# Softmax sums of the cross attention: quarters of tokens in rows, a smaller reciprocal, shuffles, and no unread products

**Profile.** How to read it: one execution, slowest core, us unless ns; L and a number is a source line. 1 busy time by engine, 2 the same in 40 slices (tenths; PEclk the granted TensorE clock), 3 DMA queues, 4 the chain that set the end, 5 groups by cost and what they waited for, 6 DMA issues and landing times.

```text
span 1364.6 us, 19112 instructions
## 1 busy us (share of the span) xinstructions
PE 1288.8 (94%) x7622; PEld 953.5 (70%) x7622; DVE 984.8 (72%) x1417; ACT 642.7 (47%) x942; POOL 139.4 (10%) x220
## 2 busy tenths in 40 slices
PE   8786868999899999999999999999999999999997
PEld 6453536667655555558888788888888888888886
DVE  7999997898799888848676655655646555555566
ACT  5787664346468877874433432322223223223233
POOL 5000003000524433310000000000000000000000
PEclk9898889999999999989999999999999999999999
DMA  5000001003612212203000011201101102010001
GB/s 140 1 1 0 0 1 35 1 1 133 200 49 70 60 52 55 59 29 109 16 1 16 16 55 41 72 21 39 47 9 47 39 16 70 16 39 16 0 16 47
DMA packets 40328, 55.78 MB, mean 41 GB/s; under 512 B 9552, under 2 KB 26624, under 8 KB 40240
## 3 DMA queue, kind: packets, MB, share of 16 engines
q1 hardware_dynamic: 35056, 43.67, 10.7%
q0 software_dynamic: 3648, 10.09, 2.5%
q10 hardware_dynamic: 1536, 0.81, 0.2%
HBM read 43.73 MB, written 10.55 MB: 40 GB/s over the span
## 4 chain that ended last, share of the span: by engine, by line
PE 52%; DVE 2%; ACT 0%; issue 0%; ACTq 0%; DVEq 0%
PE PS L2502 25%; PE PS L2515 24%; PE PS L2265 1%; PE PS L114 0%; PE PS L2528 0%; PE PS L2246 0%; PE PS L2279 0%; DVE OT_all L2663 0%; DVE r_st L2341 0%; DVE r_on L2358 0%; DVE r_on L2338 0%; PE PS L2540 0%; DVE X L2350 0%; DVE x_mid L2654 0%; ACT X L2624 0%
## 5 line engine op out<-in xcount | busy, mean ns | idle before, releaser
L2585 ACT ACTIVATE x_g<-PS,x_bias 128x512 f32<-128x512 f32 x256 | 175.8, 687 | 493.0 <-PE PS L2502 492.9
L2502 PE MATMUL PS<-x_h,x_w 128*128 128x512 f32 x1536 | 398.6, 395 | 0.0
L2515 PE MATMUL PS<-x_mid,x_w 128*128 128x512 f32 x1488 | 383.9, 393 | 1.1 <-DVE x_w L2237 1.1
L2502 PEld LDWEIGHTS PS<-x_h,x_w 128*128 128x128 f32 x1536 | 285.9, 188 | 64.7
L2515 PEld LDWEIGHTS PS<-x_mid,x_w 128*128 128x128 f32 x1488 | 279.6, 188 | 65.6 <-DVE x_w L2237 1.6
L2654 DVE CAST x_mid<-x_g 128x512 fp32r<-128x512 f32 x256 | 109.3, 427 | 268.0 <-ACT x_g L2585 267.7
L2104 DVE TENSOR_REDUCE a_M<-PS 128x2 f32<-128x1024 f32 (+1 forms) x144 | 173.1, 1223 | 24.6 <-PE PS L1801 18.5
L2656 DVE TENSOR_TENSOR x_mid<-x_g,x_mid 128x512 fp32r<-128x512 f32 x256 | 177.2, 692 | 8.8
L2042 ACT ACTIVATE f_parts<-PS 128x512 f32<-128x512 f32 x224 | 120.7, 601 | 36.5 <-PE PS L1855 24.9
L1878 PE MATMUL PS<-f_parts,aV 128*32 128x256 f32 (+1 forms) x960 | 75.1, 394 | 0.2 <-POOL f_parts L1689 0.2
L526 DVE TENSOR_TENSOR_SCAN qh<-decay,qh 128x1024 f32<-128x1024 f32 x32 | 73.0, 2282 | 0.0
(11 more groups left out here) (383 smaller groups left out, 1593.9 us busy)
## 6 DMA issues: line engine op xcount, KB each, us to landing
x_raw<-L_ffn_e_w SPq DMA_DIRECT2D x32, 512.0 KB, 3.8
qk_parts<-f_parts SPq DMA_DIRECT2D x16, 512.0 KB, 3.3
x_wb<-route_w POOLq DMA_DIRECT2D x31, 256.0 KB, 3.4
aQ<-qk_parts SPq DMA_DIRECT2D x96, 64.0 KB, 2.5
aK<-qk_parts SPq DMA_DIRECT2D x60, 64.0 KB, 2.7
X<-x SPq DMA_DIRECT2D x4, 512.0 KB, 7.5
aK<-qk_parts SPq DMA_DIRECT2D x36, 48.0 KB, 2.0
out<-X SPq DMA_DIRECT2D x3, 512.0 KB, 2.9
```

The costliest lines, as they stand in the source:

```text
L2502: last = e.matmul(PS[:, f % 2, :], w1[n % 2][u][:, kt, f * P:(f + 1) * P], self.rows(v, k)[:, kt, :], start=m == 0 and kt == 0, stop=m == ...
L2515: last = e.matmul(PS[:, 2 + 2 * (it % 2) + d, :], w2[n % 2][v][:, f, d * P:(d + 1) * P], mid[u][:, f % RM, :], start=f == 0 and m == 0, st ...
L2585: e.activation(g[s % RG][:, :], PS[:, f % 2, :], ACT.Gelu, bias=b1[:, n, f:f + 1]).then_inc(A.sem, 1)
```

**Old kernel.**

| what | value |
|---|---|
| median of three runs | 1365.08 us |
| profiled execution, span | 1364.6 us |
| TensorE matmul busy | 1288.8 us (94%) |
| VectorE busy | 984.8 us (72%) |
| ScalarE busy | 642.7 us (47%) |
| stretch 255 to 276 us, within the cross attention | TensorE 20.86 us of 21.00, VectorE 18.86 us |

**Reference program.**

```python
q = (x_q @ W_q.T).reshape(b, nq, H, HD)          # H = 16 heads, HD = 16
c_kv = x_kv @ W_kv_down.T
c_sel = c_kv[jnp.arange(b)[:, None, None], indices]   # 64 indices a token
kv = (c_sel @ W_kv_up.T).reshape(b, nq, K, 2, H, HD)
k = kv[:, :, :, 0]
v = kv[:, :, :, 1]
scores = jnp.einsum('bqhd,bqkhd->bqkh', q, k) * SCALE
attn = jax.nn.softmax(scores, axis=2)
out = jnp.einsum('bqkh,bqkhd->bqhd', attn, v).reshape(b, nq, d)
return out @ W_out.T
```

**Modification.** The ones matrix gets four forms (`halfc`), one for each quarter of 128 tokens. Within a pair's 32 rows of bank 7, quarter c goes to rows 8c to 8c + 7, each head's sum four times over, and the other rows get zeros added: four matmuls of 128 columns accumulate where one of 512 columns stood. The reciprocal reads 128 columns. Four shuffles within groups of 32 partitions spread the result over the 512 columns of `rs`, each row of a head reading the copy of its quarter. GpSimd builds `halfc` ahead. The four products with the identity that nothing reads, ahead of the output projection, are taken out, and the projection is split two and two tiles around `turn_aug`, where it was three and one.

```diff
+        s_z, s_spread = self.sem("cb_z"), self.sem("cb_spread")
+        halfc, rc = sb("c_halfc", [P, TB, TB, 2, 4]), sb("c_rc", [P, KD, P])
+        spread = [[8 * c + 4 * (p // HD) for p in range(2 * HD)] for c in range(TB)]
...
+                e.memset(halfc[:, :, :, :, :], 0.0).then_inc(s_z, 1)
+                e.wait_ge(s_z, 2)
+                for c in range(TB):
+                    e.tensor_copy(halfc[:, c, c, :, :], self.half[:, :, 0:4]).then_inc(s_z, 1)
...
-                    for r in range(4):
-                        last = e.matmul(PS[32 * r:32 * r + 32, 7, :], self.half[:, :, :].rearrange("p h d -> p (h d)"),
-                                        pr[:, 4 * g + r, :], start=True, stop=True)
+                    if m == 0 and g == 0:
+                        e.wait_ge(s_z, 2 + TB)
+                    for c in range(TB):
+                        for r in range(4):
+                            last = e.matmul(PS[32 * r:32 * r + 32, 7, 0:P], halfc[:, c, :, :, :].rearrange("p c h x -> p (c h x)"),
+                                            pr[:, 4 * g + r, c * P:(c + 1) * P], start=c == 0, stop=c == TB - 1, skip_group_check=True)
...
-                    for _ in range(4):
-                        e.matmul(PS[:, EB[0], :].rearrange("p (c n) -> p c n", n=P), identr[:, :], identr[:, :].unsqueeze(1).broadcast_to((P, TB, P)), start=True, stop=True)
-                    wout(m, range(TB - 1))
+                    wout(m, range(TB // 2))
                     turn_aug(m + 1)
-                    wout(m, range(TB - 1, TB))
+                    wout(m, range(TB // 2, TB))
...
                 def divide(m, g):
                     e.wait_ge(S3.sem, S3.at(f"pv{g}", m))
-                    e.reciprocal(rs[:, g, :], PS[:, 7, :]).then_inc(V2.sem, 1)
+                    e.reciprocal(rc[:, g, :], PS[:, 7, 0:P]).then_inc(V2.sem, 1)
                     e.wait_ge(V2.sem, V2.at(f"rs{g}", m))
+                    for c in range(TB):
+                        last = e.stream_shuffle(rs[:, g, c * P:(c + 1) * P], rc[:, g, :], spread[c])
+                    last.then_inc(s_spread, 1)
+                    e.wait_ge(s_spread, KD * m + g + 1)
                     e.tensor_tensor(oT[:, g, :], PS[:, 6, :], rs[:, g, :], ALU.mult).then_inc(V2.sem, 1)
```

More of the change, by code:

```diff
@@ L1044, in cross_blocks @@
         NP_ = H // 2
-        s_z = self.sem("cb_z")
+        s_z, s_spread = self.sem("cb_z"), self.sem("cb_spread")
+        halfc, rc = sb("c_halfc", [P, TB, TB, 2, 4]), sb("c_rc", [P, KD, P])
+        spread = [[8 * c + 4 * (p // HD) for p in range(2 * HD)] for c in range(TB)]
         for m in range(2, NB):
```

**Predicted.** TensorE, nearly always busy in the four cross attention blocks, was taken as the bound; 0.2 us in each of the first two, 0.7 and 0.3 us, 1.4 us in all, added pieces counted, gave 1363.8 us, range 1361.2 to 1366.8.

**Effect.** Change in run time: -0.35%.

The changed kernel takes 1360.87 us (median of 5 runs, 1358.95 to 1363.14) against 1365.08 us (now of 5 runs, 1364.41 to 1366.44). The medians are 4.2 us apart, or 0.31%. The ratio of the runs, which is not the quotient of the two medians, is 0.9965, with a 95% interval of 0.9955 to 0.9976: faster by 0.24 to 0.45%. The profiled execution spans 1361.4 us against 1364.6 us. It is the slowest of the changed kernel's five, at 1363.14 us.

A forecast was written before the change was run, and what follows sets the result against it.

The forecast's parts named there:

- what a block saves has to come out of TensorE's order: Four cross attention blocks: TensorE nearly always busy, VectorE almost as much, so any saving must come from TensorE's order.
- The division: Each of eight divisions in the cross attention was to be about 1.4 us shorter.
- The reciprocal of a quarter: On VectorE: a quarter of the elements should take about 0.9 us, where 128x512 took 3.36 us.
- the four shuffles: Added after the reciprocal: four of 128x128, perhaps 0.25 us each, an estimate.
- The sums: 32 pieces of 128 columns for 8 of 512: about 0.96 us, plus 0.1 us a group, 0.8 us in all.
- The way to the slower side: Weight loads not hidden behind 128-column pieces: 0.8 us a group, 6.4 us, about 1370 us; slower by over 0.2%: chance 0.12.
- the shift of TensorE's order: Projection about 1.0 us earlier; 0.2 us left in each of blocks one and two, perhaps 0.7 us in the third.
- a new wait: TensorE waits 0.5 to 0.7 us ahead of the transposes, for maxima that still follow the division and end near 276.0.
- the new split: Two projection tiles, not one, now stand behind the transposes: 0.85 us more than before.
- the forecast's 1.0 us: Output projection starts about 1.0 us earlier, at 273.7.
- The last block: Fourth cross attention block: 0.3 us gained, as other products fill the division's time.

**Why the prediction was wrong.**

The main cause of the measured gain is that two parts of the change work together. A division (reciprocal, shuffles, product) takes VectorE 2.64 us where it took 4.08 us, so it ends before TensorE has finished the next block's scores, and the output projection needs no wait. Only then does TensorE's time in the four unread products ahead of the projection come out as time. With the products out and the old division kept, the four blocks of the cross attention were 0.08 us shorter; with the short division and the products kept, 1.90 us shorter; with both, and the old split of the projection (three tiles ahead of the transposes, one behind), 4.77 us shorter. The 2.8 us above the sum of the parts are three blocks of 0.93 us, TensorE's time in the unread products. The new split, two and two, then gives 0.85 us back. That leaves 3.92 us, and the runs show 4.2 us (1365.08 to 1360.87 us).

Point by point:

- That what a block saves has to come out of TensorE's order held: with 1.4 us less a division on VectorE and TensorE's products unchanged, the first two blocks gained 0.4 us each.
- The division was forecast 1.4 us shorter; it is 1.44 us. The reciprocal of a quarter takes 0.96 us (forecast 0.9), the four shuffles 0.95 us (forecast 1.0).
- The sums were charged with 0.1 us for each of eight groups, 0.8 us in all, for the smaller pieces. They cost 0.02 us a group, 0.99 us for 0.97. The way to the slower side, weight loads that don't hide behind pieces of 128 columns, did not come.
- The step that failed is the shift of TensorE's order: the projection starts 1.0 us earlier, a new wait and the new split take most of it back, and of 1.0 us some 0.2 us is left in each of the first two blocks and 0.7 us in the third. They gained 0.92, 0.93 and 1.67 us. Both of its terms were mis-sized. The gain before any loss, which the kernel with the old split shows, is 1.28, 1.36 and 1.75 us, and not 1.0. The loss by the new split is 0.36, 0.43 and 0.08 us, and not 0.8, 0.8 and 0.3.
- The gain was sized too small in two places. In the second block the projection starts 1.22 us earlier (19.79 to 18.57 us from the block's start), about the 1.23 us from the start of the unread products to that of the projection before: 0.92 us of products and 0.31 us of waiting for the division. The forecast's 1.0 us is this less 0.2 us, which fits its charge for two groups of sums; they cost 0.04 us. And another 0.10 us lies in the projection's first twelve pieces, which took 2.69 us after a wait and take 2.59 us without one.
- The loss was sized too large for two reasons. First, the maxima of the next block's scores, which the transposes wait for, were moved with the projection's start, by 1.0 us; but they follow the division on VectorE, and start 1.42 us earlier (19.65 to 18.23 us from the block's start). So the wait ahead of the transposes is 0.33 us and not 0.5 to 0.7 us. Second, the transposes before the change did not follow the maxima at once: the maxima ended at 276.95 us, but TensorE was in the third tile of the projection until 277.43 us. So the transposes moved by 1.85 us within the block (22.48 to 20.63 us), and with 0.85 us more projection behind them 1.0 us is left, not 0.2. This second reason is a reading of the forecast's 1.0 us less 0.85 us.
- In the third block the division ended 20.05 us into the block, 0.3 us later than in the second, so the wait that fell away was longer: the short division alone took 0.75 us off it. The last block has no unread products in the way; its projection waited 0.29 us for the division and now shows no wait, and it gained 0.40 us (forecast 0.3 us).
- In sum 3.9 us against a forecast of 1.4 us: 1.45 us of the difference lie in the first two blocks, 0.97 us in the third and 0.1 us in the last. The parts and their directions were as forecast, the sizes of the order's shift were not, and the range was built about them.

A simple account of TensorE would have been nearer: 0.92 us of products leave each of three blocks, and the wait ahead of the projection goes too, as long as no new wait opens. The moves of single waits were subtracted in place of that account, and one was subtracted from the wrong base.

**What to carry to other kernels.**

Filler work that an engine does while it waits is free only while the wait lasts, and worth its full time once the wait is gone: shorten what is waited for and take the filler out in the same step, since either alone shows little (here 1.90 and 0.08 us, and 4.77 us together). For an engine that is nearly always busy, first count what work and what waits leave its order, and only then ask which new wait opens. An order that was split to suit an old wait is to be tried again after the change: here the old split, three tiles and one, was 0.85 us shorter than the new over the four blocks, a difference that whole runs (1360.99 and 1360.87 us) are too noisy to show.

**What the runs showed of the hardware.**

- A short wait of TensorE costs more than the gap between two records. Ahead of the projection the kernel before shows 0.15 us between the end of the unread products (274.59) and the next start (274.74), and no idle time in the row of the matmul; taking the wait away saved 0.31 us from start to start and 0.10 us more in the pieces after it. With the projection split two and two in the changed kernel, the transposes' row reads 0.17 us of idle time where the start-to-start distance grew by 0.33 us. The rows of the weight loads read 0.57 us of idle time in both cases: what is waited for is itself loaded as weights, so the load can't run ahead of its product, which it does by 0.2 us where nothing waits (274.30 and 274.50 us ahead of the changed kernel's projection). The Trainium skill, "Perfetto Trace Analysis", section "Tensor Engine Instruction (MATMUL, LD_WEIGHTS)", says that a matmul's reported end is estimated from its size and not observed. These rows agree: the last product of the scores is recorded to 274.67 us in the changed kernel, and the projection starts at 274.50 us. Starts are what to measure between.
- With four column groups of 32, the weight loads of f32 pieces of 128 columns cost next to nothing more than those of 512: 32 pieces went by in 0.99 us (31 ns a piece), 8 of 512 columns in 0.97 us.
- The reciprocal on VectorE costs 3.354 us for 512 columns and 0.958 us for 128, so 6.24 ns a column (their difference over 384), where the product of 512 columns took 0.69 us.
- A shuffle of 128 columns is recorded with 0.30 us, but four in a row start 0.21 us apart, each with its own load of the selection (0.01 us). The Trainium skill, "VectorE: DVE Perf Modes", section "The perf-mode tier table (the rule you actually need)", gives about 2,400 ns for 2,048 elements; by that, 128 would take an estimated 0.15 us. The trace has 0.21 us a shuffle. The rest would fit a fixed part for each shuffle; no run here separates it.
- Six executions of the same early stages had mean granted clocks from 0.95 down to 0.74 between 40 and 60 us, and the lower it was, the later the cross attention started: 228.18 to 232.14 us, 4.0 us apart, as much as the change is worth. What makes an execution take the one or the other is open.
